# Graph attention kernel: three small VectorE operations of each batch moved to TensorE, ScalarE and GpSimd

### What is the reference?

```python
h = (x @ W).reshape(n, NHEAD, OUT_FEATS)
h_l = (a_l * h).sum(-1)
h_r = (a_r * h).sum(-1)
e = h_l[row] + h_r[col]
e = jnp.where(e > 0, e, ALPHA * e)          # ALPHA = 0.2
m = jax.ops.segment_max(e, row, num_segments=n)
ex = jnp.exp(e - m[row])
denom = jax.ops.segment_sum(ex, row, num_segments=n)
att = ex / (denom[row] + 1e-16)
msg = att[:, :, None] * h[col]
out = jax.ops.segment_sum(msg, row, num_segments=n)
```

### Which lines change?

The 8 matmuls of a batch that each gave 24 columns (two values by three pieces by four heads) become 24 matmuls of 8 columns: three for each block of edges, with the same one-hot matrix, accumulated in PSUM (start at the first piece, stop at the third). So `hme` is now that PSUM area itself, VectorE's sum over the pieces is gone, and two operations of VectorE (`ez`, `es`) read PSUM. The copy of the last maximum into the next batch's `gmx` goes from VectorE to ScalarE, two batches on in its stream. The difference `mdiff` goes from VectorE to GpSimd, which does it between gathers, in step 1 of the third batch on.

```diff
--- before.py
+++ after.py
@@ -288,7 +288,6 @@
             "p (s e n t) -> p s e n t", s=2, e=ME, t=2)[:, :, :, :, 1]
         hl_high = hl.rearrange("p t q h -> p (t q h)").bitcast(BF16).rearrange(
             "p (t q h u) -> p t q h u", t=NT, q=3, u=2)[:, :, :, :, 1]
-        hme = sb("hme", [P, BG * GJ, 2, NH1])
         mdiff = sb("mdiff", [P, 2, NH1])
         mscale = sb("mscale", [P, 2, NH1])
         ez = sb("ez", [P, BG * GJ, NH1])
@@ -626,7 +625,20 @@
             pool.wait_ge(s("hr_out"), 32)
             pool.wait_ge(s("rows_out"), 16)

+            def top_step(e):
+
+                r = e.slot(2)
+                pool.wait_ge(s("hm_steps"), 2 * e.n + 2)
+                if not e.first(2):
+                    pool.wait_ge(s("mscale"), e.n - 1)
+                alone(pool)
+                pool.tensor_tensor(mdiff[:, r, :], hmx[:, r, 0, 1, 0, :], hmx[:, r, 1, 1, 0, :], ALU.subtract).then_inc(
+                    s("mdiff"), 1)
+
             def gather1(st):
+                e = batch(st).back(3)
+                if st.u % BG == 1 and e.real():
+                    top_step(e)
                 if not st.real():
                     return
                 if st.u % BG == 0:
@@ -641,7 +653,7 @@
                         bounds_check=last_row(st, 16), oob_is_err=False).then_inc(
                             rows_in(st.slot(16)), 16)

-            run(pool, NG, 16, 0, gather1)
+            run(pool, NG, 16, 13, gather1)


         @block.scalar
@@ -873,6 +885,10 @@
                     else:
                         act.copy(hmx[:, ob.slot(2), 1 + o.u % BG, 0, :, :],
                                  own.rearrange("p a q n -> p (a q) n")).then_inc(s("hl_set"), 1)
+                e = b.back(2)
+                if g == 0 and e.real():
+                    act.wait_ge(s("mfw"), e.n + 1)
+                    act.copy(gmx[:, 1 - e.slot(2), :, 0], mfw[:, :, BG]).then_inc(s("carry"), 1)
                 e = b.back(3)
                 if g == 0 and e.real():
                     r = e.slot(2)
@@ -1205,6 +1221,8 @@

                 r = b.slot(2)
                 dve.wait_ge(s("gmax"), last.n + 1)
+                if not b.first(1):
+                    dve.wait_ge(s("carry"), b.n)
                 dve.tensor_tensor(seen[:, :, :, :], gmx[:, r, :, :].unsqueeze(2).to_broadcast([P, NH1, ME, ME]),
                                   apart[:, bass.ds(b.n, 1), :, :].to_broadcast([P, NH1, ME, ME]),
                                   ALU.add).then_inc(s("seen"), 1)
@@ -1214,9 +1232,9 @@
                 dve.wait_ge(s("hl_set"), last.n + 1)
                 if not b.first(2):
                     dve.wait_ge(s("hm_mm"), b.n - 1)
+                    dve.wait_ge(s("mdiff"), b.n - 1)
                 dve.tensor_tensor(zz[:, :, :], mfw[:, :, :].rearrange("p h e -> p e h"), hmx[:, r, :, 0, 0, :],
                                   ALU.add).then_inc(s("zz"), 1)
-                dve.tensor_copy(gmx[:, 1 - r, :, 0], mfw[:, :, BG]).then_inc(s("carry"), 1)
                 dve.wait_ge(s("zz"), b.n + 1)
                 top_of, high = hmx[:, r, :, 1, :, :], hmx_high[:, r, :, 3 * NH1:6 * NH1]
                 dve.scalar_tensor_tensor(top_of[:, :, 0, :], zz[:, :, :], SLOPE, zz[:, :, :], ALU.mult,
@@ -1227,11 +1245,6 @@
                 dve.wait_ge(s("hm_steps"), 2 * b.n + 2)
                 dve.tensor_tensor(top_of[:, :, 2, :], top_of[:, :, 1, :], high[:, :, NH1:2 * NH1],
                                   ALU.subtract).then_inc(s("hm_ready"), 1)
-                if not b.first(2):
-                    dve.wait_ge(s("mscale"), b.n - 1)
-                dve.wait_ge(s("carry"), b.n + 1)
-                dve.tensor_tensor(mdiff[:, r, :], hmx[:, r, 0, 1, 0, :], hmx[:, r, 1, 1, 0, :], ALU.subtract).then_inc(
-                    s("mdiff"), 1)

             def layer1(st):
                 g, b = st.u % BG, batch(st)
@@ -1264,12 +1277,9 @@
                 e = b.back(1)
                 if g == 2 and e.real():
                     q, r = e.slot(4), e.slot(2)
-                    spread = ps[:, 6, 0:BG * GJ * 2 * PARTS].rearrange("p (c m q h) -> p c m h q", m=2, q=3, h=NH1)
+                    hme = ps[:, 6, 0:BG * GJ * 2 * NH1].rearrange("p (c m h) -> p c m h", m=2, h=NH1)
                     rows = row1_g[:, BG * q:BG * q + BG, :, :].rearrange("p s c n -> p (s c) n")
                     dve.wait_ge(s("hm_mm"), e.n + 1)
-                    dve.reduce_sum(hme.rearrange("p c m h -> p (c m) h"),
-                                   spread.rearrange("p c m h q -> p (c m) h q"), axis=AX.X).then_inc(s("hm_sum"), 1)
-                    dve.wait_ge(s("hm_sum"), e.n + 1)
                     dve.tensor_tensor(ez[:, :, :], hme[:, :, 0, :], rows[:, :, HR:HP], ALU.add).then_inc(s("ez"), 1)
                     dve.wait_ge(s("ez"), e.n + 1)
                     dve.scalar_tensor_tensor(el[:, :, :], ez[:, :, :], SLOPE, ez[:, :, :], ALU.mult,
@@ -1547,11 +1557,13 @@
                     pe.wait_ge(s("onehT1"), e.n + 1)
                     pe.wait_ge(s("hm_ready"), e.n + 1)
                     if not e.first(1):
-                        pe.wait_ge(s("hm_sum"), e.n)
+                        pe.wait_ge(s("es"), e.n)
                     for c in range(BG * GJ):
-                        ins = pe.matmul(ps[:, 6, c * 2 * PARTS:(c + 1) * 2 * PARTS],
-                                        onehT1[:, e.slot(4), c * P:(c + 1) * P],
-                                        hmx_high[:, e.slot(2), 1 + c // GJ, :], start=True, stop=True)
+                        pieces = hmx_high[:, e.slot(2), 1 + c // GJ, :].rearrange("p (m q h) -> p q m h", m=2, q=3)
+                        for q in range(3):
+                            ins = pe.matmul(ps[:, 6, c * 2 * NH1:(c + 1) * 2 * NH1].rearrange("p (m h) -> p m h", m=2),
+                                            onehT1[:, e.slot(4), c * P:(c + 1) * P], pieces[:, q, :, :],
+                                            start=q == 0, stop=q == 2)
                     ins.then_inc(s("hm_mm"), 1)
                 d = st.back(13)
                 if d.real():
```

### What does the profiler show before the change?

The page is one execution under the profiler, slowest core; times in us unless marked ns, Lnnn a source line. Parts: engine busy times, 40 slices in busy tenths (PEclk is TensorE's granted clock), DMA queues, the critical chain, the costliest instruction groups (busy, mean ns, idle before and its releaser), DMA issues.

```text
span 2407.6 us, 44452 instructions
## 1 busy us (share of the span) xinstructions
PE 1930.3 (80%) x9758; PEld 1404.1 (58%) x9759; DVE 1814.0 (75%) x4310; ACT 1486.0 (62%) x5321; POOL 1466.6 (61%) x1468
## 2 busy tenths in 40 slices
PE   0959999999936888888998889954777777777774
PEld 0537777777725777777776777732444444444442
DVE  7573333333356899999999989784889888889888
ACT  2216666666626777777777777446666666666660
POOL 3717777777786556666666665226666666666660
PEclk9979999999978999999999999987999999999997
DMA  7243333333328888888889986025334343344311
GB/s 236 112 168 128 132 130 130 131 131 131 121 81 309 283 287 299 302 296 295 293 289 303 303 287 191 10 58 129 105 98 107 105 109 102 97 106 109 105 39 54
DMA packets 162160, 403.34 MB, mean 168 GB/s; under 512 B 46887, under 2 KB 59099, under 8 KB 162108
## 3 DMA queue, kind: packets, MB, share of 16 engines
q0 software_dynamic: 79360, 276.09, 35.8%
q1 hardware_dynamic: 82748, 126.67, 16.6%
HBM read 343.89 MB, written 84.72 MB: 178 GB/s over the span
## 4 chain that ended last, share of the span: by engine, by line
PE 35%; DVE 27%; issue 14%; DMA 10%; POOL 7%; DVEq 3%; ACT 3%; SPq 1%; POOLq 0%; ACTq 0%
PE ps L1407 12%; DVE gmx L1259 6%; DMA arena<-sorted_edges 6%; POOL sorted_edges L569 5%; PE ps L1393 4%; PE ps L1440 3%; PE ps L1565 3%; PE ps L1443 3%; DMA arena<-node_row,idxC 2%; DVE arena L1088 2%; PE ps L1455 2%; DVE sc L1102 2%; PE ps L1537 2%; DVE arena L1095 2%; DVE arena L1291 2%
## 5 line engine op out<-in xcount | busy, mean ns | idle before, releaser
L638 POOL DMA_INDIRECT arena<-node_row,idxC x464 | 469.2, 1011 | 260.7 <-DVE arena L1291 131.4
L569 POOL DMA_INDIRECT sorted_edges<-work,idxA x416 | 417.4, 1003 | 166.7 <-issue 164.6
L1048 DVE TENSOR_TENSOR work<-ps,b_bc 128x512 f32<-128x512 f32 x208 | 143.8, 692 | 322.7 <-PE ps L1407 322.7
L1407 PE MATMUL ps<-w_sb,arena 128*128 128x256 f32 x1664 | 386.7, 385 | 0.0
L1407 PEld LDWEIGHTS ps<-w_sb,arena 128*128 128x128 f32 x1664 | 307.6, 190 | 72.0 <-issue 34.3
L593 POOL DMA_INDIRECT work<-node_kvx,idxB x232 | 244.7, 1055 | 158.6 <-DVE arena L1119 52.1
L593 POOL DMA_INDIRECT arena<-node_kvx,idxB x232 | 240.5, 1037 | 146.3 <-issue 56.8
L708 ACT ACTIVATE work<-work 128x256 f32<-128x256 f32 x416 | 188.7, 500 | 191.9 <-DVE work L1048 191.9
L1259 DVE TENSOR_REDUCE gmx<-ps 128x4 f32<-128x1024 f32 x232 | 282.8, 1219 | 29.6 <-PE ps L1540 29.5
L1440 PE MATMUL ps<-arena,work 128*128 128x256 f32 x928 | 253.6, 397 | 59.6 <-issue 41.2
L1565 PE MATMUL ps<-arena,hq 128*128 128x260 f32 x928 | 267.0, 414 | 41.5 <-issue 39.3
(11 more groups left out here) (194 smaller groups left out, 3860.9 us busy)
## 6 DMA issues: line engine op xcount, KB each, us to landing
arena<-sorted_edges SPq DMA_DIRECT2D x232, 260.0 KB, 4.9
work<-sorted_rows SPq DMA_DIRECT2D x58, 256.0 KB, 3.7
arena<-in_edge_attr SPq DMA_DIRECT2D x25, 512.0 KB, 3.7
node_kvx<-arena SPq DMA_DIRECT2D x24, 384.0 KB, 2.3
arena<-node_row,idxC POOLq DMA_INDIRECT x464, 2.9
sorted_edges<-work,idxA POOLq DMA_INDIRECT x416, 2.5
sorted_edges<-arena SPq DMA_DIRECT2D x25, 260.0 KB
sorted_edges<-arena SPq DMA_DIRECT2D x1, 6240.0 KB
```

What stands on the lines that cost most here:

```text
L569: pool.indirect_dma_start(rec_dram[:, :], bass.IndirectOffsetOnAxis(ap=idxA[:, st.slot(8), c:c + 1], axis=0), recA[:, st.slot(8), c, :], N ...
L638: pool.indirect_dma_start(row1_g[:, st.slot(16), j, :], None, row1_dram[:, :], bass.IndirectOffsetOnAxis(ap=idxC[:, batch(st).slot(4), st. ...
L1407: ins = pe.matmul(ps[:, 5 + t, half * H:(half + 1) * H], hidT[:, r, m, half, t * P:(t + 1) * P], w2_sb[:, m, :], start=m == 0, stop=m == 1)
```

### What were the times without the change?

| | before |
|---|---|
| median of 3 runs | 2411.93 us (2402.01 to 2414.99) |
| profiled execution | 2409.45 us |
| its span in the trace | 2407.6 us |
| granted TensorE clock, mean | 0.944 |
| busy: PE, DVE, ACT, POOL | 80%, 75%, 62%, 61% |

### Faster or slower?

The edit hardly moved the run time (+0.24%).

The changed kernel took 2413.39 us (median of 33 runs, 2402.33 to 2420.79), the kernel before 2407.89 us (33 runs, 2395.48 to 2416.48). The ratio is 1.0024, 95% interval 1.0013 to 1.0035: slower by a quarter of a per cent, where 2394 us was forecast, 18 us under the 2412 us of the first three runs. The profiled execution has a span of 2413.7 us.

What follows compares the result with a forecast made beforehand. VectorE was taken to set the pace of layer 1's attention stage: 0.39 + 0.12 - 0.10 = 0.41 us per batch, times 58 batches 24 us, three quarters of it 18 us, giving 2394 us, range 2376 to 2413.

Steps and rivals of the forecast that it cites:

- The saving on VectorE: Attention stage of layer 1: 0.39 + 0.12 - 0.10 = 0.41 us per batch, times 58 batches 24 us.
- the 0.10: Two small VectorE operations reading PSUM in place of SBUF: estimated 0.05 us more each, subtracted per batch.
- three quarters of this saving would reach the end: Attention stage: 18 of 24 us counted, for stalls independent of VectorE's work and batches waiting for TensorE.
- about a tenth of the stage is stalls: Attention stage of layer 1: about a tenth is stalls that don't depend on VectorE's work.
- The extra matmuls: TensorE, 24 small matmuls for 8: 46 ns each whatever the width, 0.73 us more per batch.
- idle time of TensorE: TensorE per batch: idle 24% of 11 to 13 us, some 3 us, beside which the extra 0.73 us stands.
- the strongest way to a slower kernel: Between mask products and aggregation: all 0.73 us passed on, 19 us lost, 2431 us; slower was given 0.11.
- one more small operation: GpSimd in the attention stage, busy 64.51 of 100 us: has room for it, result made well ahead of use.

### Why was the prediction wrong?

The prediction was a gain, 18 us of 2412, since VectorE was the busiest engine of the attention loop. The kernel became 0.24% slower (ratio 1.0024, interval 1.0013 to 1.0035).

**The main cause.** A batch of four steps was held by two things of nearly the same length: VectorE's own work, and the loop of waits through the gather ring, in which VectorE frees a slot, GpSimd issues the gathers, the rows land, TensorE works on them and VectorE goes on. The change shortened only the first. With half of the gathers left out from both kernels, TensorE's waits for landing rows fell to 4.3 and 7.6 us (from 70.3 and 85.8), and the same change then brought 23.8 us: 2393.52 us with the old code, 2369.74 with the new. With all gathers it brought nothing. Per batch of four steps the gathers held up the old code by 0.2 us (12.55 against 12.33 with half of them) and the new code by 0.8 (12.74 against 11.93). The length of the loop of waits was not measured by itself. The gathers' share of the chain that ended last, issue and landing, went from 12.1 to 24.0% with the change.

**The saving on VectorE was right, even a little low.** Counted by distances between starts, it was put per batch at 0.39 us for the sum over the pieces, 0.12 for the difference (a choice between 0 and 0.22), nothing for the copy, and 0.10 lost to reading PSUM, 0.41 in all. In the trace the step that held the sum got 0.40 us shorter and the one that held the difference 0.11. The two operations that now read PSUM took 180 and 187 ns, against 194 and 201 from SBUF, so nothing was lost there, and the 0.10, for which no row stood, was wrong. The 24 us that 58 batches x 0.41 give are also what the change brought with half of the gathers left out; that they agree so closely is partly luck, since there 0.45 us were saved in these two steps and 0.05 lost in the step with the small matmuls.

**The step that failed: three quarters of this saving would reach the end.** It was read from an average share, VectorE 89% busy over 100 us, and from "about a tenth of the stage is stalls". What arrived was nothing: the kernel lost 5.5 us. The profile before had the warning: TensorE waited 70.3 us of 670 for gathered rows, and the gathers had 9.0% of the chain as landing and 3.1% as issue. In steps where TensorE waits for a landing, a faster VectorE only arrives sooner at the next wait for TensorE. With the 16 extra matmuls taken away as well (only one piece sent), the kernel was 0.24% faster than the kernel before, 6 of some 29 us; the step from the first to the second maximum of a batch was still 2.83 us on average, against 2.33 before the change.

**The extra matmuls aren't free, though cheaper each than was assumed.** They were put at 46 ns each, 0.73 us more per batch, in idle time of TensorE. From the first small matmul to the first of the aggregation the traces have 0.20 us with 8 and 0.61 with 24 (medians), so 25 ns each, at 24 columns as at 8, and 0.41 us more. (The Trainium skill, TensorE: Matmul & The Clock Gate, section Back-to-back issue gap, has an issue floor of about 25 ns for narrow matmuls; this trace agrees.) The idle time was real on average, but the matmuls stand right behind a wait for rows and before the aggregation that VectorE waits for. Alone, with VectorE's work unchanged, 16 more of them cost 0.21% (0.04 to 0.38), some 5 us. In the changed kernel, where VectorE arrives earlier, taking them away was worth half a per cent, 11 to 12 us or 0.2 us per batch (6 to 17 us by the intervals). With half of the gathers left out they cost next to nothing: the step that holds them was 2.13 us, against 2.08 in the old code. The mechanism that was named as the strongest way to a slower kernel, these matmuls before the aggregation, is thus part of the loss, but it doesn't take the saving by itself.

**GpSimd had less room than its 64% busy time said.** It was taken as able to hold one more small operation. But about 0.30 us pass between one gather and the next in which it waits for nothing that the profile shows: with these, 541 of 670 us were taken before the change (434.0 busy, 107.0 between), and only 129.3 were waits for a free slot. The small moves without the matmuls gained nothing, ratio 1.0018 (0.9997 to 1.0038), although VectorE saved 0.11 us per batch; with the difference back on VectorE the changed kernel's ratio was 1.0007 (0.9989 to 1.0024). Both point to a cost of a few us, and neither interval is narrow enough to show it. The carry copy on ScalarE was never moved alone.

**The clock was lower as well.** Over 1680 to 2280 us the granted clock was 0.94 before and 0.90 after. It isn't the number of matmuls: with 24 wide ones per batch and VectorE's work unchanged it stayed at 0.94, while with VectorE relieved and only 8 small ones it was 0.91; with half of the gathers it was 0.95 and 0.94. What goes with it is the wait for rows: 0.95 and 0.94 at 4 and 8 us of it in 670, 0.93 to 0.94 at 62 to 76, 0.90 to 0.91 at 79 to 90. After 1.75 us of such a wait TensorE went from 2.4 to 1.2 GHz within the same step, the aggregation took 2.08 us for 1.04, and VectorE idled 1.87 us. Of the mask matmuls of 512 columns (about 380 ns at the full clock), 48 of 428 took over 500 ns before the change, 80 of 423 after it, 72 of 433 with one piece sent. The Trainium skill, in TensorE: Matmul & The Clock Gate, section HAM oscillation, describes such a fall in kernels whose matmul bursts are parted by waits for DMA; this trace agrees in that, but the waits that the page tells of are longer than the 1.75 us measured here. How much of the lost saving the clock took and how much the later landing itself, no run here separates.

### What carries over to other kernels?

The busiest engine's share doesn't say that its saving reaches the end: look in the chain and in the waits for a second loop, such as a ring of buffers freed by that engine, and ask what a faster engine will then wait for. Count operations on a chained engine from start to start, not by busy time; 0.39 and 0.12 us were forecast so, 0.40 and 0.11 measured. Add to an engine's busy time the gaps between its operations that no wait explains, before counting on its idle time. Before work goes into an engine's idle time, see whether the place in its order lies between a wait for data and a result that the critical engine needs.

### What was not expected of the hardware?

With a lighter VectorE, TensorE's clock was lower: 0.91 in place of 0.94 over the same stretch with the same number of matmuls in the loop (only one piece sent). And small operations on VectorE that read 32 columns from PSUM took no longer than from SBUF, 180 against 194 ns.

A gather that GpSimd begins just behind the start of one of VectorE's multiplications of rows by weights takes longer to issue, as here in the changed kernel:

```profile
2012.06 0.69 DVE L1301 TENSOR_TENSOR arena<-arena,ew 128x520 f32<-128x520 f32 x1
...
2012.24 1.39 POOL L650 DMA_INDIRECT arena<-node_row,idxC  x1 [0.30 <-issue]
```

Between 1650 and 2320 us, 5 gathers of 428 began within 0.4 us behind such a start before the change and took 1.38 us on average; after it 39 of 423 did and took 1.35. All others took 1.01 on average. With one piece sent there were 39 and with the difference back on VectorE 40, with the copy and the difference moved alone 4 and with each small matmul issued three times 7. So where VectorE's sum was gone, GpSimd's gathers took 1.04 us on average in place of 1.01 to 1.02, some 0.2 us more per batch of 8. Whether that is a cause of the longer waits for rows or comes of GpSimd being late, no run here shows.
